# Residual stores of resid_out moved from the SyncE queue to the ScalarE queue

**Profile.** How to read it: one execution, slowest core, us unless ns; L and a number is a source line. 1 busy time by engine, 2 the same in 40 slices (tenths; PEclk the granted TensorE clock), 3 DMA queues, 4 the chain that set the end, 5 groups by cost and what they waited for, 6 DMA issues and landing times.

```text
span 2653.1 us, 19691 instructions; the slowest of 8 cores (2614.4 to 2653.1 us)
## 1 busy us (share of the span) xinstructions
PE 1579.4 (60%) x5930; PEld 593.5 (22%) x5930; DVE 1105.6 (42%) x1281; ACT 678.1 (26%) x677; POOL 36.0 (1%) x58
## 2 busy tenths in 40 slices
PE   1599984543113445455528877877587877863531
PEld 1233431221011222221102222222122222221210
DVE  4422133344665555678882243221223323224331
ACT  0000000000000000011107676664176677640000
POOL 1000000000000000000000000000000000000000
PEclk9998896775556666677766777777777777766655
DMA  7120202337321122110000000000400000002344
GB/s 152 39 32 6 75 15 81 95 89 134 103 95 64 56 62 65 48 32 0 0 0 1 0 1 0 1 1 8 135 1 0 1 1 0 1 11 88 79 102 158
DMA packets 58042, 121.39 MB, mean 46 GB/s; under 512 B 22867, under 2 KB 24403, under 8 KB 57942
## 3 DMA queue, kind: packets, MB, share of 16 engines
q1 hardware_dynamic: 31110, 103.30, 11.9%
q0 software_dynamic: 26832, 16.82, 5.0%
HBM read 98.12 MB, written 37.75 MB: 51 GB/s over the span
## 4 chain that ended last, share of the span: by engine, by line
PE 49%; DVE 20%; ACT 11%; issue 8%; DMA 6%; DVEq 4%; SPq 0%; ACTq 0%; POOL 0%; POOLq 0%
ACT fmA L1826 8%; PE pP L1852 7%; PE pP L1730 7%; DMA xcb<-xb 4%; PE pP L326 3%; PE pA L1303 3%; PE pA L1812 3%; PE pA L616 3%; PE pB L1812 3%; PE pP L1812 3%; PE pB L616 2%; DVE xcb L702 2%; PE pB L1303 2%; DVE xcb L1504 2%; DVE scf L1504 2%
## 5 line engine op out<-in xcount | busy, mean ns | idle before, releaser
L326 PE MATMUL pP<-ident,scb 128*128 128x128 bf16 x768 | 97.1, 306 | 573.9 <-DVE scb L419 250.5
L1826 ACT ACTIVATE fmA<-pA,cpool 128x1024 bf16<-128x1024 f32 x172 | 209.0, 1215 | 93.4 <-PE pA L1812 93.4
L1826 ACT ACTIVATE fmA<-pP,cpool 128x1024 bf16<-128x1024 f32 x170 | 206.6, 1215 | 92.3 <-PE pP L1812 92.3
L1826 ACT ACTIVATE fmA<-pB,cpool 128x1024 bf16<-128x1024 f32 x170 | 206.6, 1215 | 87.4 <-PE pB L1812 82.3
L326 PEld LDWEIGHTS pP<-ident,scb 128*128 128x128 bf16 x768 | 74.3, 138 | 613.9 <-issue 613.9
L1852 PE MATMUL pP<-fmA,h 128*64 128x512 bf16 x512 | 189.0, 550 | 4.6 <-ACT fmA L1826 2.8
L1730 PE MATMUL pP<-fmA,h 128*64 128x512 bf16 x512 | 186.3, 544 | 8.1 <-ACT fmA L1826 7.3
L1863 DVE COPY Wb<-pP 64x1024 f32<-64x1024 f32 x32 | 39.1, 1222 | 360.3 <-PE pP L1852 360.3
L1812 PE MATMUL pA<-h 64*128 64x512 bf16 x344 | 120.9, 437 | 53.5 <-ACT fmA L1826 47.0
L1812 PE MATMUL pB<-h 64*128 64x512 bf16 x340 | 120.0, 438 | 51.2 <-ACT fmA L1826 44.7
L1812 PE MATMUL pP<-h 64*128 64x512 bf16 x340 | 119.1, 435 | 51.6 <-ACT fmA L1826 45.2
(11 more groups left out here) (216 smaller groups left out, 2119.9 us busy)
## 6 DMA issues: line engine op xcount, KB each, us to landing
xcb<-xb SPq DMA_DIRECT2D x88, 512.0 KB, 4.0
xb<-xcb SPq DMA_DIRECT2D x48, 512.0 KB, 2.9
xcb<-x SPq DMA_DIRECT2D x32, 512.0 KB, 4.7
y<-xcb SPq DMA_DIRECT2D x16, 512.0 KB, 2.9
skew<-h SPq DMA_DIRECT2D x16, 256.0 KB, 2.8
Wb<-aWk POOLq DMA_DIRECT2D x1, 2048.0 KB, 21.4
h<-aWv POOLq DMA_DIRECT2D x1, 2048.0 KB, 36.0
Wb<-aWq POOLq DMA_DIRECT2D x1, 2048.0 KB, 17.8
```

What stands on the lines that cost most here:

```text
L326: mmi = t.transpose(pTb[:, base + 128 * j:base + 128 * (j + 1)], src_bf[:, 128 * j:128 * (j + 1)], ident[:])
L1826: c.inc(s.activation(RB[:, 1024 * sc:1024 * (sc + 1)], ps[:], AF.Sigmoid, bias=cpool[:, 0:1], scale=cpool[:, 1:2]), "S", mark=m_sg)
```

**Timings so far.**

| | before |
|---|---|
| time, median of 3 runs | 2629.65 us (2627.38 to 2670.38) |
| the profiled execution, its own time | 2654.69 us |
| its span on the slowest core | 2653.1 us |
| spans of the 8 cores | 2614.4 to 2653.1 us |
| PE busy | 1579.4 us (60%) |
| DVE busy | 1105.6 us (42%) |
| ACT busy | 678.1 us (26%) |
| chain that ended last | PE 49%, DVE 20%, ACT 11%, issue 8%, DMA 6% |
| of it DMA xcb<-xb | 4% |
| queue q1 (hardware) | 103.30 MB, 11.9% of 16 engines |

**Task.**

```python
x = x + attn_a(layernorm(x))     # holographic binding: circular products over D
x = x + ffn(layernorm(x))        # 8 experts of rank 16, the top 2 mixed
x = x + attn_b(layernorm(x))     # 16 heads of 64, sigmoid attention with gates
x = x + ffn(layernorm(x))        # the same ffn weights again
# x: 8 x 2048 x 1024 float32; one core has 2048 x 1024
# ffn:
cw  = softmax_over_top2(xs @ Wg)              # 8 weights for each token
hw  = einsum('td,edr->ter', xs, A) * cw[..., None]
out = einsum('ter,erd->td', hw, B)
```

**Modification.** The stores of `resid_out` are issued by ScalarE instead of SyncE, and they use four semaphores of their own (dn0 to dn3) in rotation. The loads stay on SyncE with the eight semaphores that they had. At the end of the program SyncE also waits for the four new semaphores. Slots, adds, matmuls and the waits of each load and store on other work are as they were.

```diff
@@ SEMS
 SEMS = (["T", "V", "S", "G"] + [f"dm{i}" for i in range(8)]
+        + [f"dn{i}" for i in range(4)]
         + [f"dg{i}" for i in range(80)])
@@ Ctx.dma
             s = f"dg{self.dmgi}"
             self.dmgi += 1
+        elif pool == "n":
+            s = f"dn{self.dmni % 4}"
+            self.dmni += 1
         else:
@@ resid_out
-            @op("y")
-            def _(y, tc=tc, m_ev=m_ev, m_st=m_st):
-                c.wait(y, m_ev)
-                c.dma(y, lambda: y.dma_start(
+            @op("s")
+            def _(s, tc=tc, m_ev=m_ev, m_st=m_st):
+                c.wait(s, m_ev)
+                c.dma(s, lambda: s.dma_start(
                     out=xrows(resid_dst, tc),
-                    in_=xv_of(tc)), "m", mark=m_st)
+                    in_=xv_of(tc)), "n", mark=m_st)
@@ the last block of SyncE
                 for i in range(8):
                     c.wait(y, f"END:dm{i}")
+                for i in range(4):
+                    c.wait(y, f"END:dn{i}")
```

More of the change, by code:

```diff
@@ L34, in __init__ @@
         self.dmai = 0
+        self.dmni = 0
         self.dmgi = 0
@@ L702, in _ @@
                 c.inc(v.tensor_tensor(xv, ps[:], xv, ALU.add), "V", mark=m_ev)
-            @op("y")
-            def _(y, tc=tc, m_ev=m_ev, m_st=m_st):
-                c.wait(y, m_ev)
-                c.dma(y, lambda: y.dma_start(
+            @op("s")
+            def _(s, tc=tc, m_ev=m_ev, m_st=m_st):
+                c.wait(s, m_ev)
+                c.dma(s, lambda: s.dma_start(
                     out=xrows(resid_dst, tc),
-                    in_=xv_of(tc)), "m", mark=m_st)
+                    in_=xv_of(tc)), "n", mark=m_st)
                 if tapname is not None:
-                    c.dma(y, lambda: y.dma_start(
+                    c.dma(s, lambda: s.dma_start(
                         out=xrows(dtap[tapname], tc),
-                        in_=xv_of(tc)), "m", mark=m_st + "t")
+                        in_=xv_of(tc)), "n", mark=m_st + "t")
             if hook is not None:
@@ L2027, in _emit @@
             c.tbl[f"END:dm{i}"] = (f"dm{i}", c.cnt[f"dm{i}"])
+        for i in range(4):
+            c.tbl[f"END:dn{i}"] = (f"dn{i}", c.cnt[f"dn{i}"])
         for i in range(80):
```

**Forecast.** Only the third call was taken as transfer-bound, by load t+1 behind store t, which waits for add t. Sixteen tiles fall from 97 to 69 us, gaining 28 us, or 19 with longer landings; 26 taken: 2604 us, range 2594 to 2626.

**Outcome.** Change in run time: -0.7%.

The time fell from 2630.72 us to 2611.2 us (medians of 30 runs each). The ratio is 0.993, with a 95% interval of 0.9912 to 0.9949, and so the gain is 0.7% or 18.4 us (2630.72 x 0.007), between 13.4 and 23.2 us. 26 us had been forecast. The ratio and its interval leave out runs that a lower granted clock on one die had made longer, and in the profile shown before two cores (6 and 7, at 0.721 against 0.725 to 0.731) reached the third call over 20 us later than the other six, so calls of `resid_out` are compared by their own length and not by the span.

A forecast was written before the change was run, and what follows sets the result against it.

The forecast's parts named there:

- The first two calls gain and lose nothing: First two calls: adds wait for TensorE or the layernorm, a 0.34 us store issue ends before the square root; counted nothing.
- the rival: First two calls: ScalarE's 32 store issues each delay the layernorm's square root 1.5 us, costing 48 us, 2650 us; no separate chance.
- The old pace is a closed round in which the second slot buys nothing: Third call before: load landing, add, store issue, next load issue take 6.06 us a tile, 97 us for sixteen.
- The new pace is a slot's round of load, add, store and handovers, shared by two slots: Third call after: 4.1, 1.23, 2.9 and about 0.4 us make 8.6 us, 4.3 us a tile, 69 us for sixteen.
- The size of the landings: Third call: load 4.1 us, store 2.9 us; if each is 0.6 us longer, 4.9 us a tile and gain 19 us.

**Why the prediction was right, and where it missed.**

The main cause of the measured outcome is that in the last call of `resid_out` the loads were freed from the adds. Before, SyncE's list put load t+1 behind store t, and store t waited for add t, so a tile was one closed round of 6.06 us and the call took 96.5 us (mean over cores). With the stores on ScalarE it took 71.4 us, and the kernel went from 2630.72 to 2611.2 us. With the second queue kept and only a wait put in that holds load t+1 until add t, it took 100.4 us, and the time was that of the kernel before (ratio 1.0, 0.9959 to 1.004). With load t+1 put ahead of store t in SyncE's own list and no second queue it took 88.2 us. So freeing the loads from the adds is needed for any gain, and by itself, on one list, it is worth 8.2 of the 25 us; the other 17 us came with a list of the stores' own: there a load that waits for its slot no longer holds the next store, and a store needn't leave right behind a load. These two were not measured apart.

**The first two calls gain and lose nothing: right.** Their adds wait for TensorE or for the layernorm and not for loads. A store issue on ScalarE takes 0.33 us and ended 1.6 us before the square root was asked for, so the rival, in which each of the 32 stores there held the layernorm up by 1.5 us, 48 us in all, did not occur. With only the last call changed the median was 2608.4 us (four runs), against 2611.2 us with all three, and the stretch of the first two calls took 376.8 and 377.3 us, against 376.3 us before. A cost of a us or so is not excluded.

**The old pace is a closed round in which the second slot buys nothing: right.** Four slots in the last call, without the change, left it at 96.4 us and the time at a ratio of 0.9994.

**The new pace is a slot's round of load, add, store and handovers, shared by two slots: right.** The fastest core had load landings of 4.0 us and store landings of 2.8 us: 4.0 + 1.23 + 2.8 + 0.4 = 8.4 us, 4.2 us a tile, 67 us for sixteen, and it took 65.8 us. When the two slots were made four, the call fell to 50.8 us and the time to a ratio of 0.9799, so the slots did bind and the transfers did not.

**The size of the landings: this is the step that missed.** The prediction counted 2.9 us for a store and 4.1 us for a load and allowed up to 0.6 us more for each, as each load "now meets a store of the other slot, but it did so before as well". What it passed over is who goes first. Before, each store was issued 0.4 to 0.6 us ahead of the load that it met, with a median landing of 2.9 us on all cores. After, the two lists run freely, and on some cores the store leaves with the load or behind it: one that left 0.08 us behind landed in 6.0 us. Of the 128 stores of the eight cores, the 21 that left with a load or up to 1.3 us behind one landed in 5.3 us (median), the others in 2.8 us. The core on which the call was slowest, with ten of these 21, had a median store landing of about 4.4 us over the call, and 4.2 + 1.23 + 4.4 + 0.4 = 10.2 us make 5.1 us a tile and 82 us; it took 80.8 us. The store's term was up to 1.5 us too small for each round, eight rounds for each slot, 12 us on such a core. On the mean core it was hardly off: that gained 25 us in this call, close to the 26 us forecast, while the two on which the call was slowest gained only 15 and 18 us. The time gained 18.4 us (13.4 to 23.2 us). No kernel here made the stores leave ahead of the loads on two queues, so that their order is what slowed these cores rests on the counts above, and on two kernels in which it was set by the code: a store 0.47 us behind a load on one queue landed in 5.0 us, and one about 0.05 us from a load on two queues in 5.1 us.

Why 25 us in the call became 18.4 us in the time is known in part. The span averaged over the eight cores fell from 2622.3 to 2599.8 us, by 22.5 us, and that of the slowest core from 2629.7 to 2610.6 us, by 19.1 us (medians over 17 runs of the kernel before, which were taken with the experiments, and 26 of the kernel with the change). So some 3 us are lost because a program ends with its slowest core, and this core gained less than the mean. That need not be the core with the slowest call: in the profiled execution that one reached the call early, at 2512.0 us, and was done at 2602.0 us, while the core that ended last, at 2607.6 us, reached it at 2524.9 us and took 73.5 us for it. The rest is within what the arrival at the last call varies by: in the one profiled execution of each kernel its mean over cores lay between 2515.2 and 2519.1 us, apart from the profile before, in which two cores were late. It was not separated further.

The Trainium skill, page "DMA: Bandwidth & Descriptors", section "Queues, rings and completion order", says that each DMA engine takes turns, packet by packet, between the queue rows that have work for it. The runs agree with that as far as they go: a store and a load sent about 0.05 us apart on two queues landed after 5.1 and 4.9 us (medians over cores), so both were late. On one queue it was the order that counted, for the store above all: it landed in 2.9 us when sent first, before the change, and in 5.0 to 5.3 us when sent second, in the reordered list, while the load took 4.1 to 4.2 us when second and 4.2 to 4.6 us when first. The same page, section "Issuing engines are not separate DMA queues", says that starting transfers from several engines only saves the sequencer's time to initiate them. As to throughput this holds here: the second queue with the old coupling gained nothing. As to the time of this kernel it does not: the second list let a load pass a store that was still waiting for its data, worth 25 us in one call, where the 0.5 us or so from a store's issue to the next load's on the one list (0.49 us in one tile) is 8 us over sixteen tiles.

**What to carry to other kernels.**

A list that issues loads and stores in program order ties each load to whatever the store ahead of it waits for; look for an engine that waits for its load while the loads' queue waits for that same engine, and free the loads, by another issuer or by putting them ahead in the same list. Then ask what closes the next round: here it was the landing of a store in one of two slots, and two more slots, which were worth nothing before, took another 21 us off the call. Issue order within a pair of transfers is worth a look too: the store landed in 2.9 us when it went first on one queue and in 5.0 us when it went second, and when both left together on two queues, both were late.

**What was not expected of the hardware.**

The landing of a 512 KB store hung on what left beside it more than on the load of the DMA engines. It took 2.9 us when it was 0.5 us ahead of a load on one queue, 5.0 us when it was 0.47 us behind one on one queue, and 5.1 us when it left about 0.05 us from one on two queues, though the DMA engines were as busy in the last call of this last kernel (share 0.48 on core 0) as in that of the kernel before (0.50). At a share of 0.90, with four slots, it took 5.5 us, so their load counts as well. The same program then ran its last call in 65.8 us on one core and 80.8 us on another, where before the change all eight lay within 2.1 us.
